# Loading x before the constants, normalising inside the relation products, and summing buckets by halves in a two-layer graph and expert network

### What is the reference?

```python
x = x + gnn0(layernorm(x))    # t[r] = h @ weight[r]; msg = t[etype, src]; relu(segment_sum(msg, dst) + bias)
x = x + ffn0(layernorm(x))    # router, top 2 of 8 experts, silu(h w1) * (h w3) @ w2, gated sum
x = x + gnn1(layernorm(x))    # mean over neighbours, relu, squared differences per edge, tanh
x = x + ffn1(layernorm(x))    # router, top 2 of 8 experts, gelu(h w1 + b1) @ w2 + b2, gated sum

def _layernorm(x, axis=-1, eps=1e-05):
    m = jnp.mean(x, axis=axis, keepdims=True)
    v = jnp.var(x, axis=axis, keepdims=True)
    return (x - m) / jnp.sqrt(v + eps)
```

### What was edited?

SP issues x right behind the edge arrays and ahead of ten constants. DVE no longer waits for the constants at its start but ahead of the ranking, and applies the relation weights behind the statistics instead of ahead of them. ACT normalises four tiles, then starts the relation products, and normalises two more tiles in each of the next rounds. In the ranking with 25 buckets, one strided reduction over the buckets is replaced by additions of halves (12, 6 and 3 buckets of 392 at a time, then three of 392). In `unpack` the two permuted halves are joined before the wait for the list instead of after it.

```diff
@@ sync: loads
                 sp.dma_start(raw[:, i, :], a[name]).then_inc(edges_in, 16)
+            sp.wait_ge(zero_set, 1)
+            sp.dma_start(x[:, 0:T - 1, :], a["x"][0:full, :].rearrange("(t p) d -> p t d", p=P)
+                         ).then_inc(x_in, 16)
+            sp.dma_start(x[0:N - full, T - 1, :], a["x"][full:N, :]).then_inc(x_in, 16)
             sp.dma_start(consts[:, :], a["c_mats"]).then_inc(consts_in, 16)
...
             sp.dma_start(dump[:, :], a["c_dump"]).then_inc(consts_in, 16)
-            sp.wait_ge(zero_set, 1)
-            sp.dma_start(x[:, 0:T - 1, :], a["x"][0:full, :].rearrange("(t p) d -> p t d", p=P)
-                         ).then_inc(x_in, 16)
-            sp.dma_start(x[0:N - full, T - 1, :], a["x"][full:N, :]).then_inc(x_in, 16)
@@ scalar
-            def normalise():
-                act.wait_ge(scaled, 1)
-                for t in range(T + 1):
-                    if t < T:
-                        act.activation(hn[:, t, :], x[:, t, :], ACT.Identity, bias=mean[:, t:t + 1]).then_inc(centered, 1)
-                    if t:
-                        act.wait_ge(centered, t)
-                        act.activation(hn[:, t - 1, :], hn[:, t - 1, :], ACT.Copy, scale=rstd[:, t - 1:t]
-                                       ).then_inc(normed, 1)
+            def normalise(t):
+                act.activation(hn[:, t, :], x[:, t, :], ACT.Identity, bias=mean[:, t:t + 1]).then_inc(centered, 1)
+                act.wait_ge(centered, t + 1)
+                act.activation(hn[:, t, :], hn[:, t, :], ACT.Copy, scale=rstd[:, t:t + 1]).then_inc(normed, 1)
...
             def relations():
+                act.wait_ge(scaled, 1)
+                for t in range(4):
+                    normalise(t)
                 hT_copy(0)
                 hT_copy(1)
                 z_copy(0)
...
                         hT_copy(t + 2)
+                    for n in range(4 + 2 * t, min(6 + 2 * t, T)):
+                        normalise(n)
...
-            normalise()
             relations()
@@ vector: rank_items
-                then(dve.tensor_reduce(result, scans.rearrange("p b c -> p c b"), AX_X, ALU.add))
+                if b < T:
+                    then(dve.tensor_reduce(result, scans.rearrange("p b c -> p c b"), AX_X, ALU.add))
+                    return
+                n = b - 1
+                while n % 2 == 0:
+                    n //= 2
+                    then(dve.tensor_tensor(scans_flat[:, 0:n * c], scans_flat[:, 0:n * c], scans_flat[:, n * c:2 * n * c], ALU.add))
+                for j in (*range(1, n), b - 1):
+                    last = dve.tensor_tensor(result if j == b - 1 else scans[:, 0, :], scans[:, 0, :], scans[:, j, :], ALU.add)
+                    then(last)
@@ vector: unpack
+                dve.wait_ge(permuted, CP)
+                then(dve.tensor_copy(gloc[:, :], ps[:, 5, 0:KS]))
+                then(dve.scalar_tensor_tensor(gloc[:, :], ps[:, 4, 0:KS], float(1 << HALF_BITS), gloc[:, :],
+                                              ALU.mult, ALU.add))
                 dve.wait_ge(list_in, 16)
-                dve.wait_ge(permuted, CP)
-                then(dve.tensor_copy(gloc[:, :], packed))
-                then(dve.tensor_tensor(gloc[:, :], gloc[:, :], ps[:, 5, 0:KS], ALU.add))
-                then(dve.scalar_tensor_tensor(packed, ps[:, 4, 0:KS], float(1 << HALF_BITS), gloc[:, :],
-                                              ALU.mult, ALU.add))
+                then(dve.tensor_tensor(packed, packed, gloc[:, :], ALU.add))
@@ vector: main
-            dve.wait_ge(consts_in, 160)
...
             read_edges()
-            relation_weights()
             dve.wait_ge(x_in, 32)
             layer_norm(1)
+            relation_weights()
+            dve.wait_ge(consts_in, 160)
             sort_edges()
```

### What did one profiled run look like?

The page is one execution under the profiler, slowest core; times in us unless marked ns, Lnnn a source line. Parts: engine busy times, 40 slices in busy tenths (PEclk is TensorE's granted clock), DMA queues, the critical chain, the costliest instruction groups (busy, mean ns, idle before and its releaser), DMA issues.

```text
span 2543.0 us, 33234 instructions
## 1 busy us (share of the span) xinstructions
PE 2093.0 (82%) x9664; PEld 1219.3 (48%) x9665; DVE 1015.9 (40%) x2315; ACT 1011.3 (40%) x2314; POOL 1379.1 (54%) x1151
## 2 busy tenths in 40 slices
PE   1999698999999539988888847999369999993993
PEld 0444333444444426666566523887224444442662
DVE  6899754444444542111111137101471122216334
ACT  4677366888888202111111103433362222221331
POOL 0287677777777658888888867666200000000672
PEclk9999789999999569999999968999889999996997
DMA  3665467774445632222222252787333333323235
GB/s 99 215 145 126 147 237 260 259 246 138 139 117 90 169 71 25 27 23 27 26 23 24 26 123 12 179 195 176 61 100 104 111 105 103 101 89 116 86 97 180
DMA packets 174624, 292.20 MB, mean 115 GB/s; under 512 B 76901, under 2 KB 117880, under 8 KB 170927
## 3 DMA queue, kind: packets, MB, share of 16 engines
q1 hardware_dynamic: 83759, 208.42, 26.3%
q0 software_dynamic: 90752, 82.34, 17.8%
HBM read 200.46 MB, written 92.08 MB: 115 GB/s over the span
## 4 chain that ended last, share of the span: by engine, by line
PE 44%; POOL 26%; DVE 11%; issue 8%; DMA 7%; ACT 2%; SPq 2%; DVEq 0%; POOLq 0%; ACTq 0%
POOL links L547 20%; PE ps L1014 15%; PE ps L943 7%; PE ps L958 5%; PE ps L956 4%; DMA links<-shared,perm_pos 3%; DVE arena L1289 3%; PE ps L1052 2%; PE ps L1070 2%; POOL results L566 2%; POOL hn L560 2%; POOL arena L534 2%; PE ps L899 2%; PE ps L968 1%; DVE arena L1286 1%
## 5 line engine op out<-in xcount | busy, mean ns | idle before, releaser
L547 POOL DMA_INDIRECT links<-shared,perm_pos x392 | 614.6, 1568 | 202.5 <-issue 121.8
L534 POOL DMA_INDIRECT arena<-rel_table,gidx x416 | 404.4, 972 | 138.3 <-issue 90.8
L560 POOL DMA_INDIRECT hn<-hn_table,tok_rows x112 | 110.1, 983 | 602.7 <-DVEq L1596 559.3
L1014 PE MATMUL ps<-arena 128*128 128x512 bf16 x1875 | 418.2, 379 | 13.4 <-DVE arena L1442 13.3
L689 ACT ACTIVATE ps<-ps,code_of 128x512 f32<-128x512 f32 x520 | 343.0, 660 | 122.7 <-PE ps L958 106.2
L765 ACT CAST arena<-arena 128x1024 f16<-128x1024 f32 (+4 forms) x150 | 161.9, 1080 | 416.3 <-PE ps L1014 273.4
L943 PE MATMUL ps<-arena 128*128 128x256 f32 x832 | 272.8, 413 | 32.2 <-DMA arena<-rel_table,gidx 30.2
L1047 PE MATMUL ps<-arena,hn 128*128 x896 | 273.4, 458 | 28.4 <-issue 27.4
L1014 PEld LDWEIGHTS ps<-arena 128*128 128x128 f16 x1875 | 179.1, 97 | 233.8 <-DVE arena L1442 16.0
L1406 DVE TENSOR_TENSOR hn<-hn,ps 128x256 f32 x416 | 175.3, 421 | 280.7 <-PE ps L943 182.4
L994 PE MATMUL ps<-arena 128*128 128x257 bf16 (+1 forms) x1875 | 217.1, 276 | 54.1 <-ACT arena L765 53.5
(11 more groups left out here) (241 smaller groups left out, 2642.9 us busy)
## 6 DMA issues: line engine op xcount, KB each, us to landing
links<-arena SPq DMA_DIRECT2D x25, 1600.0 KB, 6.8
rel_table<-arena SPq DMA_DIRECT2D x25, 1024.0 KB
arena<-links SPq DMA_DIRECT2D x50, 512.0 KB, 4.2
arena<-links SPq DMA_DIRECT2D x25, 832.0 KB, 4.4
arena<-links SPq DMA_DIRECT2D x25, 768.0 KB
arena<-in_w SPq DMA_DIRECT2D x32, 341.0 KB, 4.3
arena<-results SPq DMA_DIRECT2D x16, 640.0 KB, 9.4
arena<-links SPq DMA_DIRECT2D x25, 384.0 KB, 3.4
```

What stands on the lines that cost most here:

```text
L534: pool.indirect_dma_start(gath[k % (2 * GB)], None, rel_table[:, :], bass.IndirectOffsetOnAxis(ap=gidx[:, k:k + 1], axis=0),).then_inc(gat ...
L547: pool.indirect_dma_start(links[:, :], bass.IndirectOffsetOnAxis(ap=link_i[:, k:k + 1], axis=0), shared[:, k:k + 1], None, compute_op=ALU.add,
L1014: last = pe.matmul(ps[:, n % 2, :], links_h[:, i % 2, (c - c0) * P:(c - c0 + 1) * P], parts[:, :, part, c, 0:D], start=(c == 0 and part == 0),
```

### What were the times without the change?

| what | value |
|---|---|
| median of 3 runs | 2550.64 us (2545.12 to 2560.13) |
| the profiled execution | 2544.82 us, span 2543.0 us |
| busy share of the span | PE 82%, POOL 54%, DVE 40%, ACT 40% |
| PE busy, 0 to 56 us | 1.50 us |
| PE busy, 56 to 109 us | 53.00 us |
| DVE busy, 133 to 276 us | 142.66 us of 143 |
| first relation set-up product on PE | starts at 55.84 us |
| last list step of `unpack` / first gather on POOL | 283.56 us / 284.21 us |

### What was predicted before the run?

One chain through statistics, ranking and places, then scatter and permutation, was taken to bound the first gather and everything later. Gains of 16 us there plus 1 us from unpacking, about 17 us, gave 2533 us, between 2521 and 2544.

### What happened to the run time?

Change in run time: -0.31%.

The kernel takes 2545.62 us (median of 20 runs) against 2551.68 us (median of 20 runs) for the one before; the ratio is 0.9969, with a 95% interval of 0.9955 to 0.9984. That is 0.31%, or about 8 us, less; the ratio leaves out executions in a slower state of the chip, the medians hold them. The forecast was 2533 us, 17 us less. The profiled execution took 2536.48 us with a span of 2534.7 us, 8.3 us less than the span before.

What follows compares the result with a forecast made beforehand.

Steps and rivals of the forecast that it cites:

- its reduction save 7 us: Ranking's sum over buckets: additions by halves were estimated at 11 us instead of 17.97 us, 7 us gained.
- the sum of 16 us: Head of the kernel: earlier ranking start and shorter reduction together bring the scatter's places some 16 us earlier.
- the first term: Ranking's start: x near 14 to 15 us and weights no longer in front, start near 26 us, 9 us gained.
- the scatter keeps its rate: POOL's scatter: 112 DMAs of 1207 ns with 34 us of issue gaps, 169 us in all, should stay so.
- The step that failed: Relation products: normalising four tiles first starts them some 25 us earlier and keeps tile 13 clear of the permutation's start.
- products and scatter would meet the same stores: Rival case's first half: products and scatter, both earlier, meet the same stores; with a slower summing stage, about 2565 us.
- a summing stage at a lower granted clock: Rival case's second half: summing stage slowed, as slices at 0.5 and 0.6; about 2565 us; slower by over 0.5%: 0.07.

### Why was the prediction wrong?

**The direction and the mechanism of the ranking were right.** The forecast was that the ranking would start 9 us earlier and its reduction save 7 us, so that the scatter's places come some 16 us earlier. The trace has 7.5 us (27.93 against 35.45) and 7.1 us (10.9 against 17.97, the estimate was 11), with 2.1 us more between them from the shorter wait for the bucket counts, 1.1 instead of 3.2 us: 16.6 us in all (85.29 against 101.91). So the sum of 16 us came out partly by luck: the first term was too large, and the shorter wait stood in no term. The first term fell short because x was there at 16.75 us and not at 14 to 15. The traffic suggests why, though no run tests it: SP issued the constants behind x from 7.84 us on, and the 4.8 MB moved in the first 18 us are some 1.0 MB more than x and the edges hold. That the scatter keeps its rate was right too: 1212 ns per DMA against 1207.

**The step that failed was that the relation products, starting some 25 us earlier because ACT normalises only four tiles first, would reach tile 13 clear of the permutation's start.** (At tile 13 the permutation's products join the relation products in PE's program.) The products did start 24 us earlier (31.80 against 55.84 us), but PE runs its products in the order of its program, and behind tile 1 stand the two small products that count the ranking's buckets. Before, that order cost PE nothing: the scan (20.6 us) ended at about 63 us and PE came there at 66 (DVE waited 3.2 us for the answer). In the changed kernel PE was there at 43.3 us and the scan ended at 55.5. PE stood 12.6 us, and ACT's first scaling at tile 13 came at 107.40 us, only 8.7 us earlier than before (116.12). The Trainium skill (PSUM — Partial Sum Buffer, section Engine vs sequencer instructions) says that matmuls start and complete in program order; the trace agrees, with not one relation product between 43.3 and 55.9 us.

**What that did to the sum.** The permutation needs both DVE's one-hot matrices and PE's arrival at tile 13. DVE was ready 16.6 us earlier and then waited 14.98 us instead of 7.26 before its fourth group (three groups of one-hot matrices have buffers), which gives 8.9 us at its resumption (111.56 against 120.44), 9.0 us at the load of the list, and with a shorter unpacking 10.1 us at the first gather (274.13 against 284.21). The scatter, on which the forecast had counted, was done 10.6 us before the list was loaded. It had not set the end before the change either: DVE's wait of 7.26 us for PE was already there, and the scatter was done 3.7 us before the list was loaded. So without an earlier tile 13 the end could not move; the forecast named both the scatter and the permutation, but took the sum from the scatter and the ranking alone.

**The cause is shown by moving the count.** With nothing changed but the two small products put behind tile 4 instead of tile 1, tile 13 came at 90.51 us, the permutation waited for PE nowhere, and the first gather started at 264.17 us: 20.0 us before that of the kernel before, twice the change's gain there. The median was 2537.14 us against 2553.44 and the ratio 0.9951 (0.9925 to 0.9976), an interval that overlaps the changed kernel's 0.9969 (0.9955 to 0.9984): the traces show the cause, the whole times alone would not. The rest of the change, in the order as it was made, is worth what PE's wait leaves of it: with the halves alone the first gather did not come earlier (285.77 us against 284.21) and the ratio was 1.0; with all tiles normalised ahead of the products, as before, it started only 2.2 us later than with the overlap (276.30 against 274.13). With the count behind tile 4 but the one reduction kept, it started at 271.86 us, so the halves are then worth 7.7 us.

**The stores were at most a small part.** The forecast feared that products and scatter would meet the same stores. In the changed kernel ACT waited 4.4 us for stores of products up to tile 13, but in the kernel before it had waited 4.9 us there, so the change brought no new loss. With the count later these waits are gone: tile 13 then comes at 90.51 us, 4 us behind the scatter's first DMA (86.48), and ACT has copied out twelve of the thirteen tiles ahead of it before the scatter starts, where the changed kernel had copied out eight. Of the 16.9 us that tile 13 gains by this move, 11.6 us are PE's wait (12.6 against 1.0) and about 2 us the lower clock behind it (below), which leaves an estimate of some 3 us for the stores; no run separates these.

**From the first gather to the end.** Of 10.1 us at the first gather, 8.3 us reach the end of the profiled execution, and the ratio's 0.31% is 8 us. With the count later 20.0 us at the gather became 12.7 us in the span and 0.49% (0.24 to 0.75%) in the ratio. The summing stage kept most of it: the first token load of the first expert layer started at 920.1 us before, at 911.3 with the change and at 901.8 with the count later, so 8.8 and 18.3 us are left there. The difference arises later, in the stage of the first dense sums (PE's products for the third layer), which in the six profiled executions lasted between 268.6 and 277.0 us, also where the head had hardly changed (277.0 with the halves alone, 268.6 before). Whether an earlier head lengthens that stage, or it scatters from run to run by itself, stays open. The fear of the forecast, a summing stage at a lower granted clock, did not come: from the first gather on, 276 us had a granted clock of 0.90, against 0.91 before.

### What carries over to other kernels?

An instruction that waits for another engine has a place in its own engine's program, and when one chain is moved earlier, the instructions of the other chains that stand between its parts hold it: before forecasting an earlier start, walk down that engine's program to the point where the gain is to be used and ask of each wait when it will be met. Where two parallel chains meet, the one that arrives last sets the time, so a gain on one is worth only what the other lets through: halves worth 0 us in one order were worth 7.7 us in another. So test a change of several parts also with the order of the meeting point changed, and not only part by part.

### What did the runs show that was not expected?

A stall on one engine cost more than its length. The windows view of the changed kernel (busy us of each engine, then the granted clock, the DMA share and the rate) shows the granted clock around PE's wait:

```profile
31.80:43.40 11.60, 11.55 (x32) 6.37 (x32) 11.57 (x13) 8.55 (x21) 0.00 (x0) 1.00 0.22 90
43.40:55.90 12.50, 0.00 (x0) 0.00 (x0) 12.42 (x3) 0.75 (x2) 0.00 (x0) 0.66 0.20 84
55.90:58.50 2.60, 2.56 (x11) 2.56 (x12) 1.26 (x7) 0.28 (x2) 0.00 (x0) 0.50 0.00 0
58.50:63.90 5.40, 5.40 (x15) 2.62 (x15) 5.36 (x11) 4.40 (x10) 0.00 (x0) 0.75 0.00 0
```

Full speed, the 2.4 GHz level, up to the wait; 0.66 on average over the 12.5 us in which PE did nothing; 0.50, that is the 1.2 GHz level, in the 2.6 us behind it; 0.75 in the next 5.4 us. The tile behind the wait took 6.3 us from its first `compose` (56.82) to that of the next (63.12), where one at full clock took 4.2 us (56.51 to 60.69 with the count later): an estimate of some 2 us on top of the 12.6. The Trainium skill (TensorE: Matmul & The Clock Gate, section What's actually happening) says that the clock gate has these two states and that the lower one is the default, to which PE returns when it idles; the trace agrees, with 0.50 behind the wait. With the count behind tile 4 the same stretches stay at 1.00:

```profile
43.40:55.90 12.50, 11.61 (x36) 5.53 (x35) 12.43 (x3) 12.31 (x31) 0.00 (x0) 1.00 0.61 252
55.90:58.50 2.60, 2.46 (x13) 1.79 (x14) 1.64 (x9) 1.62 (x5) 0.00 (x0) 1.00 0.58 236
```

The one reduction over buckets that lie 392 elements apart took 17.97 us for 9,800 elements, 1.83 ns each, where the halves' additions, on elements that lie side by side, took 10.9 us for 9,408 sums, 1.16 ns each with all fixed costs. The Trainium skill (SBUF — State Buffer, section Door 1: The DMA port swizzle) says that accesses which cross into a new 16-byte line each time pay a penalty; the trace agrees with it in direction, and no run here separates the stride from the operation. In the kernel before a reduction of 392 elements side by side took 0.56 us, about as long as an addition of 392 (0.57 us), which also speaks for the stride; but it makes one sum and not 392.
